# Cross-attention with a gated feed-forward layer: one fixed order of units for each engine, row maxima of four heads at once, all sums of probabilities on VectorE

**Profiler page.** One profiled execution on the slowest core, in us unless ns is written; L12 is line 12 of the kernel. 1 busy time (PEld: TensorE's weight loads), 2 busy tenths in 40 slices (PEclk: granted clock), 3 DMA queues, 4 the chain that ended last, 5 costly groups with the idle time before them and its releaser, 6 DMA issues.

```text
span 557.1 us, 7358 instructions; the slowest of 8 cores (548.9 to 557.1 us)
## 1 busy us (share of the span) xinstructions
PE 496.6 (89%) x2730; PEld 179.9 (32%) x2730; DVE 380.9 (68%) x507; ACT 286.2 (51%) x395; POOL 289.1 (52%) x243
## 2 busy tenths in 40 slices
PE   5787799899999999899998999899987978879887
PEld 1422232333334332233344332233333421114532
DVE  3599966685788874655788884655889966754422
ACT  2554566777315546776415536686413467860441
POOL 2337386998224445669315445759303339993420
PEclk9797999999998999899998999899999989999999
DMA  8828630012330013021340013021320000000101
GB/s 218 226 98 203 194 76 1 19 39 57 91 100 1 2 57 96 0 58 43 90 114 1 2 45 108 1 58 38 82 52 1 0 3 0 1 0 21 57 1 75
DMA packets 30307, 32.43 MB, mean 58 GB/s; under 512 B 5424, under 2 KB 21936, under 8 KB 30272
## 3 DMA queue, kind: packets, MB, share of 16 engines
q1 hardware_dynamic: 30272, 31.96, 21.3%
HBM read 15.10 MB, written 4.19 MB: 35 GB/s over the span
## 4 chain that ended last, share of the span: by engine, by line
PE 51%; DVE 20%; POOL 10%; ACT 8%; issue 6%; DMA 4%; SPq 1%; ACTq 0%; POOLq 0%; DVEq 0%
PE work L1034 11%; PE work L1035 10%; PE work L1036 10%; DVE maxima L951 8%; PE work L1152 5%; PE scores L1136 4%; PE scores L1203 3%; ACT shared L734 3%; POOL ln_tmp L532 3%; POOL shared L406 3%; PE work L1168 2%; DMA x_buf<-x 2%; DVE x_buf L965 2%; DMA ctx_buf<-ctx 1%; DVE stats L901 1%
## 5 line engine op out<-in xcount | busy, mean ns | idle before, releaser
L951 DVE TENSOR_REDUCE maxima<-scores 128x2 f32<-128x1024 f32 x128 | 149.7, 1218 | 23.3 <-PE scores L1203 22.8
L406 POOL TENSOR_TENSOR shared<-shared 128x1024 f32<-128x1024 f32 x44 | 122.4, 2783 | 36.4 <-ACT shared L734 33.4
L734 ACT ACTIVATE shared<-scores 128x1024 f32<-128x1024 f32 x118 | 114.7, 1025 | 33.4 <-PE scores L1136 23.2
L406 DVE TENSOR_TENSOR shared<-shared 128x1024 f32<-128x1024 f32 x44 | 74.3, 1689 | 28.4 <-ACT shared L734 28.4
L1136 PE MATMUL scores<-q_stack,k_stack 97*128 97x512 f16 x236 | 65.4, 387 | 8.9 <-ACT shared L734 8.3
L1152 PE MATMUL work<-shared,v_buf 128*32 128x512 f32 x512 | 68.8, 614 | 2.8 <-ACT shared L734 2.1
L1203 PE MATMUL scores<-k_hi,q_hi 32*128 32x512 f16 x256 | 43.2, 394 | 22.9 <-DVE maxima L951 21.5
L690 ACT ACTIVATE xn<-x_buf,ln_tmp 128x512 f32<-128x512 f32 x28 | 21.6, 808 | 71.0 <-POOL ln_tmp L532 71.0
L532 POOL TENSOR_TENSOR ln_tmp<-ln_tmp,minus_half 128x2 f32<-128x2 f32 (+1 forms) x36 | 17.5, 485 | 61.1 <-DVE ln_tmp L849 59.2
L1136 PEld LDWEIGHTS scores<-q_stack,k_stack 97*128 97x128 f16 x236 | 17.3, 98 | 73.6 <-ACT shared L734 43.2
L873 DVE SCALAR_TENSOR_TENSOR k_lo<-work,bk_col,k_hi 128x512 f16<-128x512 f32 x16 | 12.0, 749 | 33.3 <-ACT k_hi L685 33.2
(11 more groups left out here) (206 smaller groups left out, 971.5 us busy)
## 6 DMA issues: line engine op xcount, KB each, us to landing
k_stack<-k_hi SPq DMA_DIRECT2D x64, 64.0 KB, 2.0
q_stack<-q_hi SPq DMA_DIRECT2D x64, 64.0 KB, 2.0
out<-x_buf SPq DMA_DIRECT2D x16, 256.0 KB, 2.1
x_buf<-x SPq DMA_DIRECT2D x3, 1024.0 KB, 6.0
ctx_buf<-ctx SPq DMA_DIRECT2D x3, 1024.0 KB, 6.6
shared<-w_t SPq DMA_DIRECT2D x2, 1024.0 KB, 8.4
k_stack<-k_lo SPq DMA_DIRECT2D x32, 64.0 KB, 2.0
q_stack<-q_lo SPq DMA_DIRECT2D x32, 64.0 KB, 2.0
```

Of the source, the lines that this page charges most:

```text
L406: engine.tensor_tensor(prob_sum[:, heads, :], before[:, heads, :], probs[s % RING][:, heads, :], ALU.add).then_inc(sums.sem, 1)
L734: act.activation(probs[s % RING][:, 2 * pr:2 * pr + 2, :], bank[:, :, :], ACT.Exp, scale=EXP_SCALE).then_inc(exp_done.sem, 1)
L951: dve.tensor_reduce(maxima[:, HT * g + 2 * pr:HT * g + 2 * pr + 2, qt], scores[pr][:, :, :], AX_X, ALU.max).then_inc(max_done.sem, 1)
```

**Starting point.**

- time, median of 3 runs: 557.16 us (556.19 to 557.72)
- profiled execution, span of its slowest core: 557.1 us (cores: 548.9 to 557.1)
- TensorE (PE) busy: 496.6 us, 89%
- VectorE (DVE) busy: 380.9 us, 68%
- ScalarE (ACT) busy: 286.2 us, 51%
- GpSimd (POOL) busy: 289.1 us, 52%
- chain that ended last: PE 51%, DVE 20%, POOL 10%, ACT 8%, issue 6%, DMA 4%

**Computes.**

```python
x = x + attention(layernorm(x), ctx, ctx)      # q from x; k and v from ctx
#   scores = q k^T / sqrt(32); p = softmax(scores); out = (p v) @ Wo.T + bo
x = x + ffn(layernorm(x))
#   logits = x @ Wg.T + bg; top 2 of 8, gates = softmax of the two
#   h = gelu(x @ W1[e].T); out = 2 * sum_e gate[e] * (h[e] @ W2[e].T)
```

**Modification.** The steps are gone. Each engine walks through one string of units for all four batches; a unit is `kind:batch.number`, and `@bank` is its PSUM bank on TensorE. A unit can stand at any place of the string, so units of two or three batches are mixed: the string below has the B units of batch 3 ahead of the last scores of batch 2, and W1 of batch 2 among the scores of batch 3. A B unit has four heads and four banks (all 64 of them stand on banks 0 to 3, which the first pair of scores shares), scores have banks 0 to 3, everything else banks 4 to 7. The probabilities of a group are summed on VectorE into the tile of the first key block, three adds of four heads per group, and GpSimd instead scales the attention output. The transposed reciprocals go to SBUF and no longer to PSUM. In the last group the denominators need one matmul per head instead of two. The 22 warm-up matmuls are gone. The next-to-last batch's feed-forward tiles live in buffers that nothing later needs, and x of the last batch is loaded into the context's buffer. Loads begin with the key weight's first piece and the context, then x. Projections are all cut in halves (a and b), and their b half can stand apart.

```diff
-            "ST0 IV0 SK0 CT0 SQ0 NM0 NM1 NM2 CT1 NM3 CT2 XT0@0 CT3 XT1@1 XT2@2 XT3@3 K0@0 SK1 SQ1 Q0@1 SK2 B B "
...
-        WARM_UP = 22
...
+PE_ORDER = """
+Ka:0.0@7 Kb:0.0@7 XT:0.0@6 Ka:0.1@5 XT:0.1@4 XT:0.2@7 XT:0.3@6 Kb:0.1@5 Qa:0.0@4 Qb:0.0@4 Qa:0.1@7 B:0.0@0
+Qb:0.1@7 Qa:0.2@6 Ka:0.2@5 B:0.1@0 Ka:0.3@4 Qb:0.2@6 B:0.2@0 Kb:0.2@5 Kb:0.3@4 B:0.3@0 Va:0.0@7 Va:0.1@6 B:0.4@0
...
+B:3.2@0 PV:2.10@7 PV:2.11@7 PV:2.12@5 B:3.3@0 PV:2.13@5 Ka:3.2@7 Ka:3.3@4 B:3.4@0 Kb:3.2@7 Kb:3.3@4 B:3.5@0
+OP:2.0@7 B:3.6@0 OP:2.1@4 B:3.7@0 B:3.8@0 MT:3.0@6 B:3.9@0 S:2.28@0 S:2.29@2 S:2.30@0 S:2.31@2 PV:2.14@5 S:3.0@0
+S:3.1@2 PV:2.15@5 S:3.2@0 PV:3.0@6 B:3.10@0 DEN:2.3@5 B:3.11@0 OP:2.2@5 B:3.12@0 PO:2.0@7 PO:2.1@4 PO:2.2@5
...
+S:3.20@0 S:3.21@2 DEN:3.1@4 PV:3.8@7 PV:3.9@7 GT:2.0@4 S:3.22@0 S:3.23@2 W1b:2.0@6 S:3.24@0 GB:2.0@4 S:3.25@2
...
+SP_ORDER = """
+LK:0.0 LC:0.0 LC:0.1 LC:0.2 LC:0.3 LX:0.0 LX:0.1 LX:0.2 LX:0.3 LI:0.0 LQ:0.0 LB:0.0 LK:0.1 LQ:0.1 LK:0.2 LQ:0.2
...
-            for t in range(TT):
-                sp.dma_start(x_buf[0][:, t, :], x_tiles[0][:, t, :]).then_inc(first_x_in[t].sem, DMA)
-            load_piece("k", 0)
-            load_piece("q", 0)
...
+        def stands_on(kind, bank):
+            return range(bank, bank + {"S": 2, "B": 4}.get(kind, 1))
...
+        for kind, b, n, bank in pe_order:
+            if begins(kind, n):
+                prior_on_bank[kind, b, n] = {standing[i] for i in stands_on(kind, bank) if i in standing}
+                standing.update({i: (kind, b, n) for i in stands_on(kind, bank)})
...
-                        for j in range(2):
-                            rows = slice(DK * (2 * pr + j), DK * (2 * pr + j) + DK)
-                            last = pe.matmul(scores[pr][:, j, :], q_hi[rows, g, P * qt:P * qt + P],
-                                             k_hi[rows, g, :], start=True, stop=True)
-                        last.then_inc(max_ps.sem, 1)
...
+                elif kind == "B":
+                    g, qt = quad(n)
+                    pe.wait_ge(q_hi_s.sem, q_hi_s.at(b, g + 1))
+                    pe.wait_ge(k_hi_s.sem, k_hi_s.at(b, g + 1))
+                    for j in range(HT):
+                        rows = slice(DK * j, DK * j + DK)
+                        last = pe.matmul(banks[:, bank + j, :], q_hi[rows, g, P * qt:P * qt + P], k_hi[rows, g, :],
+                                         start=True, stop=True)
+                    last.then_inc(max_ps.sem, 1)
...
-                        dve.tensor_reduce(maxima[:, HT * g + 2 * pr:HT * g + 2 * pr + 2, qt], scores[pr][:, :, :],
-                                          AX_X, ALU.max).then_inc(max_done.sem, 1)
...
+                    dve.tensor_reduce(maxima[:, HT * g:HT * g + HT, qt], banks[:, bank:bank + HT, :], AX_X, ALU.max)\
+                       .then_inc(max_done.sem, 1)
...
-            engine.tensor_tensor(prob_sum[:, heads, :], before[:, heads, :], probs[s % RING][:, heads, :],
-                                 ALU.add).then_inc(sums.sem, 1)
...
+                elif kind == "SUM":
+                    g, kt = n // TT, n % TT
+                    dve.wait_ge(exp_done.sem, exp_done.at(b, 2 * n + 2))
+                    if kt == 1:
+                        dve.wait_ge(pv_done.sem, pv_done.at(b, n))
+                    else:
+                        dve.wait_ge(sum_s.sem, sum_s.at(b, SUMS * g + kt - 1))
+                    dve.tensor_tensor(probs(TT * g), probs(TT * g), probs(n), ALU.add).then_inc(sum_s.sem, 1)
...
-                dve.tensor_tensor(o_buf[g % 2][:, :], den[:, :], o_buf[g % 2][:, :], ALU.mult)\
...
+                elif kind == "SC":
+                    pool.wait_ge(inv_ready.sem, inv_ready.at(b, n + 1))
+                    pool.wait_ge(o_copied.sem, o_copied.at(b, n + 1))
+                    pool.tensor_tensor(o_buf[n % 2][:, :], den_blocks[:, :], o_buf[n % 2][:, :], ALU.mult)\
+                        .then_inc(o_scaled.sem, 1)
...
-                        parts = [prob_sums[g % 2]] + [probs[(STEPS - 1) % RING]] * (g == GROUPS - 1)
...
+                        last = pe.matmul(dst[DK * j:DK * j + DK, :], ones[:, :], first_key[n % 2][:, j, :],
+                                         start=True, stop=True)
```

More of the change, by code:

```diff
@@ L61, in at, with units @@
         return b * self.per + n
+def units(text):
+    found = []
+    for token in text.split():
+        unit, _, bank = token.partition("@")
+        kind, _, place = unit.partition(":")
+        b, n = place.split(".")
+        found.append((kind, int(b), int(n), int(bank) if bank else 0))
+    return found
 def xattn_moe_kernel(nc, x, ctx, wq_t, bq, wk_t, bk, wv_t, bv, wo_t, bo, wg_t, bg, w1_t, w2_t,
@@ L111, in xattn_moe_kernel @@
         ctx_buf = sb("ctx_buf", [P, DT, T], F32)
+        x_home = [ctx_buf if b == LAST else x_buf[b % 2] for b in range(B)]
         xn = sb("xn", [P, TT, D], F32)
@@ L133, in xattn_moe_kernel @@
[L133 to L140, removed]
@@ L143, in xattn_moe_kernel, with probs @@
-        o_buf = [sb("o_buf", [P, T], F32), ctx_buf[:, DT - 1, :]]
+        shared = sb("shared", [P, 5, HT, T], F32)
+        first_key, later_key = (shared[:, 0, :, :], shared[:, 1, :, :]), [shared[:, 1 + kt, :, :] for kt in range(TT)]
+        block_f32 = [shared[:, n, :, :] for n in range(5)]
+        def probs(s):
+            g, kt = s // TT, s % TT
+            return later_key[kt] if kt else first_key[g % 2]
+        kept_f32 = [buf[:, :, :, :].rearrange("p s t q -> p (s t q)").bitcast(F32)
+                    .rearrange("p (j q) -> p j q", j=HT) for buf in (k_buf, q_buf)]
@@ new lines, in xattn_moe_kernel @@
+        gh_block = block_f32[1].rearrange("p j q -> p (j q)").bitcast(F16).rearrange("p (s t q) -> p s t q", s=2, t=DT)
+        h_room = [kept_f32[0] if b == FREED else block_f32[4] for b in range(B)]
+        gh32_room = [(kept_f32[1] if b == FREED else block_f32[3])[:, 0:2, :] for b in range(B)]
+        x1T32_room = [(kept_f32[1] if b == FREED else block_f32[3])[:, 2:4, :] for b in range(B)]
+        gh_hi = [ctxT_hi if b == FREED else gh_block[:, 0, :, :] for b in range(B)]
+        gh_lo = [ctxT_lo if b == FREED else gh_block[:, 1, :, :] for b in range(B)]
@@ new lines, in gate_tile @@
+        def gate_tile(b, n):
+            return x1T32_room[b][:, 1, TT * EXPERTS * n:TT * EXPERTS * (n + 1)].rearrange("p (t e) -> p t e", t=TT)
+        logits, rank, gap, gate_exp, gates = ([gate_tile(b, n) for b in range(B)] for n in range(5))
+        gate_pair = [gate_tile(b, 5).rearrange("p t e -> p (t e)").bitcast(F16).rearrange("p (t e) -> p t e", t=TT)
+                     for b in range(B)]
+        gate_den = [gate_tile(b, 6)[:, 0:2, 0:TT] for b in range(B)]
+        top1 = [gate_tile(b, 6)[:, 2, 0:TT] for b in range(B)]
@@ L144, in xattn_moe_kernel, with expert_out @@
+        gateT = [x1T32_room[b][0:2 * EXPERTS, 0, 0:T // 2].bitcast(F16) for b in range(B)]
+        compare = TT * EXPERTS * EXPERTS
+        cmp_room = [(x_buf[LAST % 2][:, 0:2, 0:compare] if b == FREED else block_f32[1][:, 0:2, 0:compare]) for b in range(B)]
+        def expert_out(b, n):
+            return x_buf[LAST % 2][:, n, :] if b == FREED else xn[:, n, :]
+        o_buf = [sb(f"o_buf{p}", [P, T], F32) for p in range(2)]
         den_blocks = sb("den_blocks", [P, T], F32)
@@ L160, in xattn_moe_kernel @@
[L160 to L196, removed]
+        max_rows = sb("max_rows", [HALF_ROWS, 2, P], F16)
@@ new lines, in xattn_moe_kernel, with staged @@
+        stats = [sb(f"stats{n}", [P, TT, 6], F32) for n in (1, 2)]
+        moment_tmp = [sb(f"moment_tmp{n}", [P, 2, TT], F32) for n in (1, 2)]
+        ln_tmp = [sb(f"ln_tmp{n}", [P, 4, TT], F32) for n in (1, 2)]
+        banks = pb("banks", [P, 8, T], F32)
+        def staged(block):
+            return block.rearrange("p j q -> p (j q)").rearrange("p (t d) -> p t d", t=DT)
+        stage = {"k": staged(block_f32[3]), "q": staged(block_f32[4]), "v": staged(block_f32[1]),
+                 "o": v_buf[1][:, :, :], "1": staged(block_f32[3]), "2": staged(block_f32[4])}
@@ L201, in xattn_moe_kernel @@
+        ident_in, bias_in, small_in, row_in = (count(n, 0) for n in ("ident_in", "bias_in", "small_in", "row_in"))
+        bias_scaled, small_hi, small_lo = (count(n, 0) for n in ("bias_scaled", "small_hi", "small_lo"))
+        SMALLS = 4
+        ln_const, ones_set, unit_row_set = (count(n, 0) for n in ("ln_const", "ones_set", "unit_row_set"))
+        bo_ps, bo_ready = count("bo_ps", 0), count("bo_ready", 0)
+        x_in = [count(f"x_in{b}", 0) for b in range(B)]
         ctx_in = count("ctx_in", DMA)
-        stack_in = [count(f"stack_in{n}", 24 * DMA) for n in range(2)]
+        STACK_DMAS = 3 * HT
@@ L203, in xattn_moe_kernel @@
+        k_stack_in = [count(f"k_stack_in{n}", STACK_DMAS * DMA) for n in range(2)]
+        q_stack_in = [count(f"q_stack_in{n}", STACK_DMAS * DMA) for n in range(2)]
         maxrow_in = [count(f"maxrow_in{n}", DMA) for n in range(2)]
```

(163 more changed lines are left out.)

1434 lines of the change are left out of this document (644 added, 790 removed), and 10 rows, old and new, of tables (AFTER_ORDER, NEXT_TO_LAST_ORDER, PROLOGUE_ORDER).

**Forecast.** The prediction took TensorE to bound the kernel, busy 496.6 of 557.1 us. Its terms (maxima, their waiting, start, denominators, end, VectorE's sums) gave 557 - 17 - 5 - 4 - 3 - 4 + 8 = 532 us, range 513 to 555.

**Outcome.** Run time went down by 6.4%.

The kernel after the change takes 521.92 us against 556.88 us, a ratio of 0.9358 (95% interval 0.932 to 0.9395): 35 us faster. The ratios leave disturbed runs out (one of four here, 565.22 us, in which one die had a granted clock near 0.83); medians over all runs can hold some.

The account below looks back on a forecast made before the run.

Parts of the forecast that it names:

- 4 us at the end: End of the kernel: the last batch's attention gets the previous batch's feed-forward work beside it, 4 us gained.
- Four heads at once: TensorE's maxima: 64 units of four matmuls take about 26 us, 17 us less, with 5 us less idle time.
- Sums on VectorE: VectorE takes GpSimd's half of the sums, 36 to 86 us more work; local blocking of queues costs 8 us.
- The start: Before the first transposes: with key piece and context loaded first, projections fill part of the stretch, 4 us gained.
- Denominators and the end: No second denominator part in the last group, about 3 us; feed-forward work beside the last batch's attention, 4 us.
- The way to the other side: VectorE's adds stay at 3.3 us and one bank set for maxima makes TensorE wait every batch: 568 us; slower 0.13.

**Why the prediction was right, and where its sum was not.**

The forecast was 532 us with a range of 513 to 555 us; 521.9 us were measured. The direction and the range held. The gain was forecast as 25 us and was 35 us, and most of its terms were booked to the wrong cause. That the time still fell inside the range is in part luck: two terms had the wrong sign, and the largest gain had hardly a term at all.

**The main cause is the free order of units on each engine's queue, and it is one that the forecast gave no term of its own but 4 us at the end.** With both new operations (maxima of four heads at once, all sums on VectorE) in the old order of units the kernel took 587.8 us, 30 us more than the kernel before; with the new order it takes 521.9 us. With the old two-head maxima, sums on VectorE in both, the new order takes 533.6 us and the old one some 556.5 us (ratio 0.9988 to the 557.2 us before). So the order is worth 23 us with the old maxima and 66 us with the new ones. "Order" here is all that comes with it: the mixed strings, the buffers that allow them, the scaling on GpSimd, the shorter denominators, the start without warm-up. Of these only the order of the first loads, with the first units to suit, was put back by itself, and the new order of loads turned out to have lost time (below); the others weren't separated. Moving the scaling to GpSimd can hardly matter through VectorE's load, as VectorE is busy 403.8 us with both operations in the old order and 400.9 us in the new one.

Where the time went: TensorE's idle time is 586.1 - 496.5 = 89.6 us with both operations in the old order and 50.1 us in the new one. Of the 39.5 us, 34.7 are the wait ahead of the maxima (44.0 to 9.3 us; 14.8 us in a second profile of the new kernel, where one load came late). In the old order several maxima follow each other while a reduction takes 2.29 us; in the new one pieces of projections mostly stand between two of them, so that in the traced stretch they come 3 to 8 us apart. This spacing is read from the traces and wasn't varied by itself. Standing costs twice: over 175 to 212 us of the kernel with both operations in the old order TensorE is busy for 27.8 of 37 us at a mean granted clock of 0.86, a mix of the 2.4 and the 1.2 GHz level, the lower one after such waits. The value projections and the first ones of the feed-forward, which stand there, take 163.2 us in all in that kernel and 149.9 us in the new one, for the same matmuls. The Trainium skill, "TensorE: Matmul & The Clock Gate" (Part 1), says that the clock gate releases the full clock by activity and throttles again without it; these traces agree.

**Four heads at once (forecast: 17 us of matmuls and 5 us of waiting).** The size of the matmuls was right: 43.2 to 26.5 us, 16.7 us. The Trainium skill, "TensorEngine Tiling (Array Packing)" (Key Properties), says that different tiles can run matmuls in parallel; the four 32-row matmuls that are through in 0.33 us agree. But the step that this comes off the time by itself was wrong. Put into the old kernel alone it made it 585.9 us, 29 us slower: TensorE's idle time ahead of the maxima went from 22.9 to 44.0 us, and the lower clock took back most of the matmuls' gain. In the new order, going back to pairs costs 12 us. The reason that the forecast named for its caution, one set of banks for all maxima, is real and decides the sign; it was priced as a smaller gain and is a loss unless the order spaces the maxima.

**Sums on VectorE (forecast: 8 us lost).** Wrong in sign. In the old order moving them changes nothing (ratio 0.9988, 0.9974 to 1.0001), and in the new order sharing them with GpSimd again gives 566.9 us, 45 us slower, of which some 36 us also show on the cores that had no stretch at a granted clock of 0.81. GpSimd then takes 2.89 us for each half block, its adds stand in series with the scaling of the output, and it holds 21% of the chain of waits instead of 5%. That order was laid out without GpSimd's adds; what sharing would cost in an order made for it wasn't run. VectorE's whole block takes 2.53 us, in the lower part of the 2.3 to 3.3 us that were forecast. In the kernel before, each half took 1.69 us on VectorE and 2.78 us on GpSimd at the same time, so one engine alone sums a block faster than both together. The Trainium skill, "SBUF — State Buffer" (Who interferes with whom), has an exclusive lock on a port pair that the two engines share; it fits that with the sums shared in the new order adds of one size took 1.18 to 3.37 us on VectorE and 2.34 to 3.41 us on GpSimd, though no run here had an add with the other engine quite still.

**The start (forecast: 4 us gained by loading the key piece and the context first).** Wrong in sign. With x loaded first again, and the first units ordered to suit, the new kernel took 517.1 us, about 4 us less. The early projection begins at 8.44 us instead of 19.32 us, but x is late: the transposes begin at 19.79 us, against 14.85 us before the change and 14.17 us with x first. What was gained was idle time of an engine that had to wait for x later. The warm-up matmuls (7.4 us of TensorE's 28.4 us less busy time) ran while it waited for x, so their time wasn't on the path; leaving them out wasn't run by itself.

**Denominators and the end (forecast: 3 and 4 us).** The denominators' matmuls fell from 20.3 to 18.3 us, 2 us. The end isn't where the new order is good: between 300 and 460 us it has 23.7 us of idle time, of which 7.5 us where maxima of the last batch follow each other and 6.4 us where the second layer norm's result is awaited. With the 1.4 us up to 480 us that is 25.0 us, where the old kernel had 23.0 us from 300 to 520 us, so no waiting was saved there. The gain lies ahead of it: 35 to 83 us was 39.3 us of work in 48 us and is 48.0 in 48 (42.4 in the profile where a load came late).

**The way to the other side (568 us)** had VectorE's adds at 3.3 us and single banks making TensorE wait. The adds stayed at 2.5 us; the wait for single banks is just what the old order with the new operations shows, at 587.8 us.

**What to carry to other kernels.**

Price an operation together with the order that it stands in. A unit that needs all of its banks emptied before the next one can start wants other work of at least the reader's time between two of them; the same four-head maxima cost 29 us without that and gained 12 us with it. When an engine's queue is made denser, look for the slowest helper in series with it (here GpSimd at 2.9 us an add): it cost nothing in the loose order and some 36 to 45 us in the tight one, which wasn't laid out for it. And filling a wait with work that isn't next on the path, as at the start here, gains nothing if it delays the operand that is.

**What the runs showed of the hardware.**

TensorE's clock had a third value. In the first profile of the kernel after the change TensorE was busy without a break and the granted clock read 0.81, between the levels of 1.2 and 2.4 GHz; the matmuls of a projection followed each other every 0.26 us instead of 0.22 us:

```profile
36.00:40.00 4.00, 4.00 (x19) 1.51 (x18) 2.75 (x2) 4.00 (x4) 3.28 (x1) 0.81 0.95 339
```

```profile
38.83 0.44 PE L887 MATMUL banks<-ctxT_lo,wk_hi 128*128 128x512 f16 x1
39.09 0.44 PE L888 MATMUL banks<-ctxT_hi,wk_lo 128*128 128x512 f16 x1
```

The second profile of the same kernel has this stretch at full clock and TensorE just as busy:

```profile
36.00:56.00 20.00, 20.00 (x107) 7.93 (x104) 17.59 (x10) 18.13 (x18) 17.39 (x5) 1.00 1.00 240
```

Both occasions gave the same median within 0.4 us (521.9 and 521.6 us), but the stretches aren't free: with them the cores of the profiled execution took 513.6 to 518.3 us (median 516.4), and without them 511.7 to 519.1 us (median 512.5), the slowest one held up by a load that came late. The Trainium skill, "TensorE: Matmul & The Clock Gate" (Part 1), describes a peak-current limit of 13/16 of the clock, taken by a whole die when three or more of its cores run dense matmuls.
